# Layer 0's distances from a line table with ScalarE's bias, and layer 2's rows copied from SBUF to SBUF

### What does this kernel compute?

```python
# x: (8, 64, 128, 128)
x = x + L0(gn(x)); x = x + L1(gn(x)); x = x + L2(gn(x)); x = x + L3(gn(x))

# L0, for each of 6 angles
gx = xc * cos + yc * sin
gy = -xc * sin + yc * cos
rotated = grid_sample(x, gx, gy)     # bilinear, zero outside
sig = rotated.sum(axis=3)            # then 1-D filters, a 1x1 convolution, batch norm, relu

# L2, last step
for dh in range(3):
    for dw in range(3):
        out = out + xp[:, :, dh:dh + h, dw:dw + w] * wr[:, :, dh * 3 + dw]
```

### What does the change do?

In layer 0 a table LINE is built by VectorE once for each angle (16 steps): the rotated offsets of 4 rows minus iota. ScalarE takes the absolute value of LINE plus a bias, the coordinate of the step's first row, in two activations of 512 (one for each coordinate), and writes D. VectorE no longer subtracts in each step; it clamps, and it evicts the banks in ScalarE's place. LAG, by which the evictions and, before, the clamps trail the step, goes from 2 to 1. LINE has one buffer, so it is rebuilt only after ScalarE has read it for the 16 steps before. In layer 2 each image row is copied by a DMA of its own, 64 partitions of T to one partition of XY, as soon as its tile is finished: 128 DMAs in all, without DRAM between.

```diff
--- before.py
+++ after.py
@@ -74,10 +74,11 @@
     GPP = 2 * HR // GR
     UN = 16
     ROWS = (0, 1, 4, 5)
-    LAG = 2
+    LAG = 1
     STEPS = PAIRS * GPP + LAG + 2
     TENTS = PAIRS * GPP
-    CPER = 80
+    CPER = 78
+    GPA = HR // GR
     NQ = 4
     QR = HR // NQ
     QPX = QR * W
@@ -102,7 +103,10 @@
         GN = Rf[:, NPX:2 * NPX]
         XE = GN
         XT = sb("XT", [128, 128, 2, C])
-        COORD = sb("COORD", [128, 2, PAIRS * 128])
+        COORD = sb("COORD", [128, 2, NA, HR // GR])
+        LINE = sb("LINE", [128, 2, GR, 128])
+        turn = sb("turn", [128, 2, NA, GR])
+        icr = sb("icr", [128, GR])
         iota = sb("iota", [128, 128])
         ident = sb("ident", [128, 128])
         anti = sb("anti", [128, 128])
@@ -180,7 +184,8 @@
         tr_ev = sem("tr_ev")
         rot_done = sem("rot_done")
         rot_ev = sem("rot_ev")
-        diff_ready = sem("diff_ready")
+        line_ready = sem("line_ready")
+        coord_ready = sem("coord_ready")
         abs_ready = sem("abs_ready")
         tents_ready = sem("tents_ready")
         rows_evicted = sem("rows_evicted")
@@ -215,11 +220,10 @@
         def pair_no(b, p):
             return b * PAIRS + p
 
-        def subtract(g):
-
-            at = g // GPP * 128 + g % GPP * GR
-            return nc.vector.tensor_tensor(D[:, g % UN], bc(iota[:, :].unsqueeze(1).unsqueeze(1), [128, 2, GR, 128]),
-                                           bc(COORD[:, :, at:at + GR].unsqueeze(3), [128, 2, GR, 128]), ALU.subtract)
+        def line(a):
+
+            return nc.vector.tensor_tensor(LINE[:, :, :, :], bc(turn[:, :, a].unsqueeze(3), [128, 2, GR, 128]),
+                                           bc(iota[:, :].unsqueeze(1).unsqueeze(1), [128, 2, GR, 128]), ALU.subtract)
 
         def flat(g):
             return D[:, g % UN].rearrange("p a r w -> p (a r w)")
@@ -310,23 +314,19 @@
 
                 def absolute(g):
 
-                    act.wait_ge(diff_ready, g + 1)
-                    nc.scalar.activation(flat(g), flat(g), ACT.Abs).then_inc(abs_ready, 1)
-
-                def evict(g):
-
-                    act.wait_ge(rows_done, g + 1 + UN)
-                    out, rows = rows_out(g)
-                    nc.scalar.activation(out, rows, ACT.Copy).then_inc(rows_evicted, 1)
-
+                    act.wait_ge(rows_done, g + 1)
+                    if g % GPA == 0:
+                        act.wait_ge(line_ready, g // GPA + 1)
+                    for m in range(2):
+                        ins = nc.scalar.activation(D[:, g % UN, m].rearrange("p r w -> p (r w)"),
+                                                   LINE[:, m].rearrange("p r w -> p (r w)"), ACT.Abs,
+                                                   bias=COORD[:, m, g // GPA, g % GPA:g % GPA + 1])
+                    ins.then_inc(abs_ready, 1)
+
+                act.wait_ge(coord_ready, 1)
                 for step in range(STEPS):
                     if step < TENTS:
                         absolute(step)
-                    for g in evicted_after(step):
-                        if g % GPP == 0:
-
-                            act.wait_ge(sig_ready, g // GPP + 1)
-                        evict(g)
                     for n in range(1, 16, 2):
                         if step == rotated_after(n):
                             rotated_in(n)
@@ -442,6 +442,7 @@
             for q in range(1, NQ):
                 block_sum(q)
             dve.wait_ge(const_loaded, CONST)
+            v.tensor_scalar(icr[:, :], ic[:, 0:GR], ic[:, 0:1], None, ALU.subtract)
             v.memset(ones32[:, :], 1.0).then_inc(init_done, 1)
             v.tensor_scalar(bnp[:, 0:1], bn[:, 3:4], BN_EPS, None, ALU.add).then_inc(init_done, 1)
             dve.wait_ge(bn_std, 1)
@@ -524,11 +525,14 @@
                 dve.wait_ge(chain_act, b + 1)
                 ch(v.tensor_scalar(jt[:, 0, :], trig[:, 1, :], jc[:, 0:1], 63.5, ALU.mult, ALU.add))
                 ch(v.tensor_scalar(jt[:, 1, :], trig[:, 0, :], jc[:, 1:2], 63.5, ALU.mult, ALU.add))
-                icb = bc(ic[:, :].unsqueeze(1), [128, NA, HR])
-                for m in range(2):
-                    cm = COORD[:, m, :].rearrange("p (k i) -> p k i", k=NA)
-                    ch(v.tensor_tensor(cm, icb, bc(trig[:, m, :].unsqueeze(2), [128, NA, HR]), ALU.mult))
-                    ch(v.tensor_tensor(cm, cm, bc(jt[:, m, :].unsqueeze(2), [128, NA, HR]), ALU.add))
+                both = trig[:, :, :].rearrange("p m k -> p (m k)").unsqueeze(2)
+                ch(v.tensor_tensor(turn[:, :, :, :].rearrange("p m k r -> p (m k) r"), bc(icr[:, :].unsqueeze(1), [128, 2 * NA, GR]),
+                                   bc(both, [128, 2 * NA, GR]), ALU.mult))
+                line(0).then_inc(line_ready, 1)
+                cm = COORD[:, :, :, :].rearrange("p m k i -> p (m k) i")
+                ch(v.tensor_tensor(cm, bc(ic[:, 0:HR:GR].unsqueeze(1), [128, 2 * NA, GPA]), bc(both, [128, 2 * NA, GPA]), ALU.mult))
+                v.tensor_tensor(cm, cm, bc(jt[:, :, :].rearrange("p m k -> p (m k)").unsqueeze(2), [128, 2 * NA, GPA]), ALU.add
+                                ).then_inc(coord_ready, 1)
 
                 for n in range(4, 16, 2):
                     turned_in(n)
@@ -537,6 +541,12 @@
 
                     dve.wait_ge(abs_ready, g + 1)
                     v.tensor_scalar(flat(g), flat(g), 1.0, 1.0, ALU.min, ALU.subtract).then_inc(tents_ready, 1)
+
+                def evict(g):
+
+                    dve.wait_ge(rows_done, g + 1 + UN)
+                    out, rows = rows_out(g)
+                    v.tensor_copy(out, rows).then_inc(rows_evicted, 1)
 
                 def sums(p):
                     dve.wait_ge(sig_ready, b * PAIRS + p + 2)
@@ -544,13 +554,17 @@
 
                 for step in range(STEPS):
                     if step < TENTS:
-
-                        dve.wait_ge(rows_done, step + 1)
-                        subtract(step).then_inc(diff_ready, 1)
-                    if LAG <= step < TENTS + LAG:
-                        tent(step - LAG)
+                        if step % GPA == 0 and step:
+                            dve.wait_ge(abs_ready, step)
+                            line(step // GPA).then_inc(line_ready, 1)
+                        tent(step)
                     if step % GPP == UN and GPP < step < TENTS:
                         sums(step // GPP - 1)
+                    for g in evicted_after(step):
+                        if g % GPP == 0:
+
+                            dve.wait_ge(sig_ready, g // GPP + 1)
+                        evict(g)
                     for n in range(0, 16, 2):
                         if step == rotated_after(n):
                             rotated_in(n)
@@ -1433,7 +1447,7 @@
                 v.tensor_copy(YE[0:C, (S2 + 1) * h, :], half[:, 1 + (R2 - 1) * h, 1:1 + S2]).then_inc(edges_ready, 1)
 
 
-def layer2_apply(nc, R, WP, image, ahead, gn3, x3):
+def layer2_apply(nc, R, WP, image, ahead, gn3):
 
 
 
@@ -1444,8 +1458,6 @@
     NS = 8
     NW = 4
     LAG = 5
-    SENT = (0, 4, 8, 12, 14, 15, NT)
-    NQ = len(SENT) - 1
     CUT = ((0, 5), (5, TAPS))
     T = R[:, HR:2 * HR, :]
     XY = R[:, 0:C, :]
@@ -1466,7 +1478,6 @@
         sqt = sb("sqt", [128, NT])
         PROD = WP[:, 2 * NPAIR - NS * TR * 2:2 * NPAIR, :].rearrange("p n c -> p (n c)").rearrange("p (s r w) -> p s r w", s=NS, r=TR)
         P = ctx.enter_context(nc.psum_tensor("d_P", [128, 8, 512], F32))
-        x3_stored = [sem("x3_stored%d" % q) for q in range(NQ)]
         rows_loaded = sem("rows_loaded")
         ahead_loaded = sem("ahead_loaded")
         passed = sem("passed")
@@ -1518,25 +1529,13 @@
             for t, src in ahead:
                 sp.dma_start(t, src).then_inc(ahead_loaded, 16)
 
-            def rows(q, h):
-                return slice(HR * h + TR * SENT[q], HR * h + TR * SENT[q + 1])
-
-            def back(q):
-
-                sp.wait_ge(x3_stored[q], 32)
-                for h in range(2):
-                    sp.dma_start(XY[rows(q, h)], x3[rows(q, h)]).then_inc(rows_loaded, 16)
-
-            for q in range(NQ):
-
-                sp.wait_ge(acc_ev, SENT[q + 1])
-                for h in range(2):
-                    sp.dma_start(x3[rows(q, h)].rearrange("y c x -> c y x"), T[64 * h:64 * h + 64, rows(q, 0)]
-                                 ).then_inc(x3_stored[q], 16)
-                if q:
-                    back(q - 1)
-            back(NQ - 1)
-            sp.wait_ge(rows_loaded, 32 * NQ)
+            for n in range(NT):
+
+                sp.wait_ge(acc_ev, n + 1)
+                for r in range(TR * n, TR * n + TR):
+                    for h in range(2):
+                        sp.dma_start(XY[HR * h + r:HR * h + r + 1, :, :], T[64 * h:64 * h + 64, r, :]).then_inc(rows_loaded, 16)
+            sp.wait_ge(rows_loaded, 16 * W)
             sp.wait_ge(ahead_loaded, 16 * len(ahead))
 
         @block.scalar
@@ -1702,7 +1701,7 @@
```

(10 more changed lines are left out.)

### What did one profiled run look like?

How to read it: one execution, slowest core, us unless ns; L and a number is a source line. 1 busy time by engine, 2 the same in 40 slices (tenths; PEclk the granted TensorE clock), 3 DMA queues, 4 the chain that set the end, 5 groups by cost and what they waited for, 6 DMA issues and landing times. The chain is left out here.

```text
span 1053.3 us, 12862 instructions; the slowest of 8 cores (1047.9 to 1053.3 us)
## 1 busy us (share of the span) xinstructions
PE 866.8 (82%) x4698; PEld 654.7 (62%) x4698; DVE 727.1 (69%) x1044; ACT 357.0 (34%) x542; POOL 371.0 (35%) x258
## 2 busy tenths in 40 slices
PE   0566799899784999999999995787679995598995
PEld 0455699898743888877887883334324442476982
DVE  3799969958247578789887535302689994299816
ACT  3377749656057142221121120000541111276200
POOL 0000000000000004768787803600388783298305
PEclk9989999899976999999999997899999997699897
DMA  8000000000162000000000002700521357200005
GB/s 177 0 1 1 1 1 2 1 1 1 44 146 42 1 1 1 1 0 1 1 1 1 2 1 42 116 1 0 159 97 40 60 86 125 112 1 1 2 2 160
DMA packets 40271, 37.68 MB, mean 36 GB/s; under 512 B 20529, under 2 KB 38161, under 8 KB 38450
## 3 DMA queue, kind: packets, MB, share of 16 engines
q1 hardware_dynamic: 38434, 36.39, 15.4%
q10 hardware_dynamic: 1776, 0.47, 0.3%
HBM read 28.46 MB, written 8.39 MB: 35 GB/s over the span
## 5 line engine op out<-in xcount | busy, mean ns | idle before, releaser
L1056 POOL TENSOR_TENSOR lines<-lines,b_PROD 128x1024 f32<-128x1024 f32 x64 | 156.7, 2449 | 121.8 <-DVE b_PROD L1157 115.3
L221 DVE TENSOR_TENSOR a_D<-a_iota,a_COORD 128x1024 f32<-128x1024 f32 x96 | 116.6, 1216 | 20.6 <-PE a_P L389 20.6
L314 ACT ACTIVATE a_D<-a_D 128x1024 f32<-128x1024 f32 x96 | 105.3, 1097 | 52.4 <-DVE a_D L221 52.2
L389 PE MATMUL a_P<-a_D 128*128 128x128 f32 x768 | 100.1, 283 | 25.1 <-DVE a_D L539 22.3
L389 PEld LDWEIGHTS a_P<-a_D 128*128 128x128 f32 x768 | 92.7, 194 | 39.7 <-DVE a_D L539 33.4
L1050 POOL MEMSET lines<- 128x1152 f32 x2 | 2.1, 1057 | 324.4 <-POOLq L58 324.4
L1157 DVE SCALAR_TENSOR_TENSOR b_PROD<-b_P,b_b3m,b_Y 128x1024 f32<-128x1024 f32 x64 | 81.7, 1281 | 29.2 <-PE b_P L1034 29.1
L940 PE MATMUL b_P<-b_G,b_W0P 128*128 128x512 f32 x288 | 91.4, 404 | 6.1 <-ACT b_W0P L845 6.1
L1667 DVE TENSOR_TENSOR WP<-d_P,g_G 128x512 f32<-128x512 f32 x144 | 90.6, 683 | 4.3 <-PE d_P L1591 3.5
L406 PE MATMUL a_P<-lines,a_XT 128*128 128x128 f32 x768 | 89.2, 280 | 4.5 <-ACT lines L320 3.1
L406 PEld LDWEIGHTS a_P<-lines,a_XT 128*128 128x128 f32 x768 | 88.7, 197 | 5.6 <-issue 5.6
(11 more groups left out here) (321 smaller groups left out, 1461.1 us busy)
## 6 DMA issues: line engine op xcount, KB each, us to landing
WP<-in_w_pairs_dram SPq DMA_DIRECT2D x4, 2080.0 KB, 14.1
a_D<-in_x_dram SPq DMA_DIRECT2D x8, 512.0 KB, 12.8
lines<-in_x_dram SPq DMA_DIRECT2D x8, 512.0 KB, 14.1
out_dram<-lines SPq DMA_DIRECT2D x4, 1024.0 KB, 5.3
WP<-in_blocks_dram SPq DMA_DIRECT2D x12, 288.0 KB, 6.6
x_dram<-lines SPq DMA_DIRECT2D x6, 512.0 KB, 5.6
lines<-x_dram SPq DMA_DIRECT2D x6, 512.0 KB
a_XT<-in_interp_dram SPq DMA_DIRECT2D x1, 768.0 KB, 6.8
```

What stands on the lines that cost most here:

```text
L221: return nc.vector.tensor_tensor(D[:, g % UN], bc(iota[:, :].unsqueeze(1).unsqueeze(1), [128, 2, GR, 128]), bc(COORD[:, :, at:at + GR].uns ...
L314: nc.scalar.activation(flat(g), flat(g), ACT.Abs).then_inc(abs_ready, 1)
L389: mm = nc.tensor.matmul(P[:, ROWS[g % 4], 128 * r:128 * r + 128], D[:, g % UN, 0, r, :], D[:, g % UN, 1, r, :], start=True, stop=True)
L1056: nc.gpsimd.tensor_tensor(pair(T, p), pair(T, p), PROD[:, (p * ADDS + t - 1) % NS], ALU.add).then_inc(added, 1)
```

### How long did it take before?

| what | value |
|---|---|
| median time of 3 runs | 1061.74 us |
| time of the profiled execution | 1055.24 us |
| span of its slowest core | 1053.3 us |
| TensorE matmul busy | 866.8 us, 82% |
| VectorE busy | 727.1 us, 69% |
| GpSimd busy | 371.0 us, 35% |
| ScalarE busy | 357.0 us, 34% |
| line 221, subtraction, 96 times | 116.6 us |
| line 314, absolute value, 96 times | 105.3 us |
| line 539, clamp, 96 times | 65.6 us |
| line 320, eviction, 96 times | 57.3 us |

### What happened to the run time?

New time over old: 0.9739, so faster.

The kernel with the change takes 1033.84 us, median of 10 runs (1031.98 to 1046.16), against 1064.09 us before, also of 10 (1058.95 to 1083.49); the ratio is 0.9739, with a 95% interval of 0.9719 to 0.9759. That is 2.6% faster, about 28 us; the range of the prediction, 1029 to 1051 us, holds the time. In some executions some cores run at a lower granted clock and the time is longer (1046.16 us after, 1078 us and more before); the ratio and the 28 us leave these out, and where the profile of an experiment holds such a core, the spans of the other cores are compared. The profiled execution after took 1032.45 us, span 1030.6 us, so the two profiled spans differ by 1053.3 - 1030.6 = 22.7 us.

A forecast was written before the change was run, and what follows sets the result against it. VectorE was taken to pace layer 0's first pair, busy 62.79 of 67.10 us. Layer 0's 16 us and layer 2's 5 us made 21 to 22 us less than before: 1040 us, range 1029 to 1051.

The forecast's parts named there:

- VectorE as the pacer of layer 0's first pair: Layer 0, pair 0: VectorE, busy 62.79 of 67.10 us, saves 524 ns a step, 16.8 us over 32 steps; pair gains about 14.
- rebuilding the line table twice: Layer 0, steps 16 and 32: VectorE spends about 1.2 us, then waits some 1.3 us; 5 us lost together.
- an earlier start: Layer 0's first pair: LAG 1 starts TensorE about 2 us sooner.
- ScalarE just keeping up: Layer 0, each step: ScalarE's two 512-wide biased activations need about 1.32 us, within VectorE's 1376 ns.
- The later pairs: Layer 0, pairs 1 and 2: long sums hide the first 16 steps; gain nothing in pair 1, 2 us in pair 2.
- layer 0's sum: Layer 0 in total: about 14 us from pair 0, nothing from pair 1, 2 us from pair 2, giving 16 us.
- the old round trip: End of layer 2: the reload through DRAM runs 7.71 us, to 894.33 us; replacing it gains 5 us.
- The new path: End of layer 2: last tile's eight direct row copies cost about 5 us, then about 2 us to land, near 889 us.
- The strongest way to slower: Layer 2: 128 one-partition copies at 1.3 us take 166 us against mixing's 100; kernel about 1100 us; slower given 0.04.

### Why was the prediction right, and where its sum was not?

**The direction and the time.** About 22 us were forecast, 16 from layer 0 and 5 from layer 2, and about 28 were measured. Both parts are real and independent: with layer 0's change alone the kernel took 1048.20 us (12.2 us less, ratio 0.9885), with layer 2's rows alone 1047.78 us (13.4 us less, ratio 0.9874). That is the cause of the outcome: a three-engine loop that lost its pacer's largest instruction, and a DRAM round trip that stood between two layers. Layer 0 gave some 4 us less than forecast and layer 2 some 8 us more. The two errors partly cancelled, so that the sum came so near is in part luck.

**VectorE as the pacer of layer 0's first pair: right.** Before, VectorE was busy 62.79 of the 67.10 us of this pair's rows. The forecast took the 1216 ns subtraction off VectorE, gave it a 692 ns eviction, and expected 16.8 us from 32 steps, less 5 us for rebuilding the line table twice, and 2 us from an earlier start. By the means of the eight cores TensorE's first rows came 2.0 us sooner, and pair 0's rows went from 66.9 to 56.0 us, 10.9 us less. Each rebuild takes VectorE 1.21 us and then 1.46 us of waiting for the first distance, so it was priced well. With two tables in turn, the next one built 8 steps ahead, the rows took 51.7 us; the stalls thus cost 4.4 us, more than the two waits alone. No run changes LAG by itself, so the earlier start is not tied to it alone. Neither half of the swap works alone: the table with the evictions left on ScalarE fills ScalarE to 12.00 of 12.00 us and made layer 0 about 5 us longer; the evictions on VectorE with the subtraction kept made it about 50 us longer.

**ScalarE just keeping up: right, but at 0.93 of its time it is part of the limit.** In four steady steps of 5.88 us, TensorE is busy 5.84, VectorE 5.51 and ScalarE 5.50 us. A biased 512-wide activation took 708 ns, more than the 659 ns eviction used as its price, but they overlap: eight in a row took 5.00 us, so a step needs 1.25 us, against 1.32 in the forecast. The Trainium skill, "ScalarE: Activation LUTs", section "What ACT_TABLE_LOAD costs", gives about 280 ns + 0.833 ns per element for a bias from a per-partition pointer, an estimate of 707 ns for 512, and an overlap of about 93 ns; the trace agrees, with 708 ns and one activation every 625 ns.

**The later pairs: right.** Behind the first two sums TensorE still has the rest of the next pair's rows to do, the catch-up. Nothing was expected to change in pair 1's and 2 us in pair 2's; they gave 0.60 and 2.05 us.

**A cost that the forecast did not have.** This is the step of layer 0's sum that failed: it left TensorE's sums as long as they were. The rebuild at the end of a pair stalls TensorE for 4.71 us in front of the first sum. Behind that stall the granted clock was 0.81 for the sum's first 13.6 us, a mix of the 1.2 and 2.4 GHz levels, and the sum took 31.28 us instead of 28.82; before the change, with 1.42 us of idle time there, the clock was 1.00. On all eight cores the first sum was slow with one table (31.0 to 31.3 us) and took 28.82 us with two, behind 2.0 us of idle time. The second sum took 30.3 to 30.4 us on all eight cores; before the change it took 28.82 us on six cores and 31.5 on two, behind 2.3 us of idle time on all of them. By the means of the cores the two sums take back 2.3 and 0.8 us. The length of the idle time does not decide it alone: with the evictions on VectorE and the subtraction kept, the second sum took 30.9 to 31.5 us behind only 0.95 us. What else decides it stays open.

**Layer 2: the mechanism right, the size wrong.** The forecast ended the old round trip at 894.33 us, where the queue finished issuing the reloads, and took 5 us. That step failed: an issue is not a landing. The queue waited another 8.2 us for the reloads, and layer 3 began at 904.26 us. From the last tile's addition to layer 3 the round trip took 23.2 us on this core and 22.2 to 26.8 over the cores; the direct copies take 11.25 to 11.65. The new path was priced better: the forecast had the last rows land about 7 us after the last tile, 2 us of it for the landing, which no row of the trace before gave; in the trace the tile is finished at 867.87 us, the last copy is issued by 874.14 us and lands about 3 us later, some 9 us behind the tile. The Trainium skill, "DMA: Bandwidth & Descriptors", section "Anatomy of one DMA — SWDGE (gpsimd) path", says for another kind of queue that completion dominates a DMA's fixed cost and can be long when the target is HBM; here the stores to DRAM took 4.0 to 11.3 us to land and the copies inside SBUF 2.6 to 4.5 us, which goes the same way, though the copies are also smaller.

**The feared row copies did not happen.** The strongest way to slower was 1.3 us per one-partition copy, a price that no row had shown. The median was 0.58 us, and the 128 copies, issued over 97 us, ran alongside the mixing.

**What the profiled core leaves open.** Its two spans differ by 22.7 us, the timed runs by about 28. By the means of the eight cores in the two profiled executions, layer 0 gives 12.5 us and the end of layer 2 13.0, 25.5 together, close to what the two halves measured alone (12.2 and 13.4). But the stretch between them took 1.9 us longer after the change, and layer 3, which scatters by some 5 us from core to core, took 1.7 us longer, so that the mean spans differ by 21.9 us. Over more executions of the kind that the ratio uses, eight before and ten after, the mean span of a core fell by 24.5 us (1052.8 to 1028.3) and that of the slowest core by 26.0 us (1057.6 to 1031.6): the slowest core sets the time, and the cores lie closer together afterwards. The last 2 us were not assigned.

### What carries over to other kernels?

When one engine paces a loop of three, price the swap and not the removal: here an operation taken off the pacer paid only because the engine that took on the new form was relieved of another in exchange (the table alone cost 5 us); then look at what all of them are at afterwards. A table rebuilt in one buffer stalled every engine downstream at each rebuild, VectorE for 1.46 us, ScalarE for 3.15 and TensorE for 2.46 to 5.24; the stall is paid as idle time and was paid again in TensorE's clock in the first sum, as the run with two tables shows. Read the end of a DMA from what waits for it, not from the length of its issuing instruction. Read a stage on all cores: on the profiled core alone the second sum seemed to gain 1.1 us, where the mean of the eight lost 0.8.

### What did the runs show of the hardware that was not expected?

- The cost of a round trip through DRAM scattered: 22.2 to 26.8 us from the last tile to the next layer over the eight cores of one execution, with single stores landing after 4.0 to 11.3 us on the profiled core. The direct copies, on the eight cores of the kernel after, stayed within 0.4 us.
- One-partition copies (64 pieces of 512 bytes to one partition) cost about as much to issue (0.58 us median) as the stores of 128 to 512 KB did (0.61 us median), so between these two the issue time did not follow the size. The reloads from DRAM did follow it: about 0.54, 1.06 and 1.92 us for 128, 256 and 512 KB.
- The sum of 128 matmuls takes 28.82 us at full clock and 30.3 to 31.5 us where the granted clock is lower at its start (0.75 to 0.92 over its first 11 to 15 us on the cores read): 2.3 us of layer 0's gain went back in the first sum without that sum having more work.
